# Edge sums over nodes: own slot ranges for the columns of a batch, with a shared rest, and a new order of work

## What was changed

In the 64 slots that a group of nodes has in a batch, column 0 and column 1 of the batch have 12 of their own, column 2 and column 3 have 11, and 18 are shared by what is left over. The slots of one column over all groups lie beside each other, so a column touches two tiles of its own range and the two tiles with the shared one: 16 products a batch, and one-hots of 512 columns where they had 896. The ranks are computed per column, with the leftovers of earlier columns added, and VectorE masks them out of PSUM and turns them into slots. A slot tile is loaded back in 8 transfers of 11 to 18 rows where it was one of 128. The products over receivers (`sum_windows`) move from behind all slot products of a chunk to behind those of the first batch, and the order of VectorE and ScalarE in a chunk follows. The number of chunks and columns in each stage stays.

```diff
+HOMES = (12, 12, 11, 11)
+SHARED = SLOTS - sum(HOMES)
+HOME_AT = [SLOT_GROUPS * sum(HOMES[:k]) for k in range(MINI + 1)]
+SHARED_TILE = HOME_AT[MINI] // P
+HOME_TILES = 2
+COLUMN_TILES = [[HOME_AT[k] // P + a for a in range(HOME_TILES)] + list(range(SHARED_TILE, NODE_PAIRS)) for k in range(MINI)]
+COLUMN_SLOTS = len(COLUMN_TILES[0]) * P
+HOME_FIRST = [HOME_AT[k] - P * COLUMN_TILES[k][0] for k in range(MINI)]
+SHARED_FIRST = HOME_TILES * P + HOME_AT[MINI] - SHARED_TILE * P
+TILE_COLUMNS = [[(k, tiles.index(t)) for k, tiles in enumerate(COLUMN_TILES) if t in tiles] for t in range(NODE_PAIRS)]
+RUNS = [(HOME_AT[k], HOMES[k], sum(HOMES[:k])) for k in range(MINI)] + [(HOME_AT[MINI], SHARED, sum(HOMES))]
...
+            slot_rows = slot_tab.rearrange("g p w -> (g p) w")
+
+            def load_tiles(g, p, a, z):
+
+                lo = PART_FROM[p]
+                for first, rows, to in RUNS:
+                    for h in range(2):
+                        at = first + rows * (2 * g + h)
+                        e.dma_start(slots_in[p % RING][SLOTS * h + to:SLOTS * h + to + rows, a - lo:z - lo, :].rearrange("p t w -> p (t w)"),
+                                    slot_rows[at:at + rows, a * SLOT_W:z * SLOT_W]).then_inc(s_slot_in[p % RING], 16)
+
             def load_part(g, p):
 
-                lo, hi = PART_FROM[p:p + 2]
-                e.dma_start(slots_in[p % RING][:, 0:hi - lo, :].rearrange("p t w -> p (t w)"),
-                            slot_tab[bass.ds(g, 1), :, lo * SLOT_W:hi * SLOT_W].rearrange("g p w -> p (g w)")
-                            ).then_inc(s_slot_in[p % RING], 16)
+                load_tiles(g, p, *PART_FROM[p:p + 2])
...
+            def sharing_chunk(c, i, b, mode, s):
+                split_hi(i + b, c + 1, 1 - b)
+                payload_quad(c, b, mode, 0)
+                put_nodes(s + 1, 1 - b)
+                slots(i, s, b, range(0, ROUNDS))
+                split_mid(c + 1, 1 - b)
+                slots(i, s, b, range(ROUNDS, CHUNK_ROUNDS))
...
+            def mask_ranks(n):
+
+                for k in range(MINI):
+                    for a, (g, w) in enumerate(RANK_BANKS):
+                        e.wait_ge(s_ranks, len(RANK_BANKS) * (MINI * n + k) + a + 1)
+                        e.tensor_tensor(place[:, k, g:g + w, :].rearrange("p g t -> p (g t)"),
+                                        psum[:, 4 + a, 0:w * BATCH_TILES],
+                                        in_group[:, k, g:g + w, :].rearrange("p g t -> p (g t)"), ALU.mult).then_inc(s_masked, 1)
...
+                step(e.tensor_copy(flat[0], ps_found))
+                e.tensor_scalar(flat[1], flat[0], SLOTS - 1, None, ALU.bitwise_and)
+                step(e.tensor_scalar(flat[2], flat[0], SLOTS.bit_length() - 1, None, ALU.arith_shift_right))
+                for k in range(MINI):
+                    h = HOMES[k]
+                    e.tensor_scalar(beyond[:, k, :], rank_i[:, k, :], h - 0.5, None, ALU.is_gt)
+                    e.scalar_tensor_tensor(at_home[:, k, :], group[:, k, :], float(h), rank_i[:, k, :], ALU.mult, ALU.add)
+                    last = e.scalar_tensor_tensor(shared[:, k, :], group[:, k, :], float(SHARED - h), taken_i[:, k, :],
+                                                  ALU.mult, ALU.add)
+                step(last)
+                for k in range(MINI):
+                    last = e.scalar_tensor_tensor(past_home[:, k, :], shared[:, k, :],
+                                                  float(SHARED_FIRST - HOME_FIRST[k] - SHARED), beyond[:, k, :], ALU.add, ALU.mult)
+                step(last)
+                for k in range(MINI):
+                    last = e.scalar_tensor_tensor(by_chunk[:, k, :, :], at_home[:, k, :].rearrange("p (c m) -> p c m", m=MINIS),
+                                                  float(HOME_FIRST[k] - HOMES[k]),
+                                                  past_home[:, k, :].rearrange("p (c m) -> p c m", m=MINIS), ALU.add, ALU.add)
+                step(last)
+                assert steps[0] == PRE_SLOTS[n], (n, steps)
...
+                step(in_groups(0, range(11, SLOT_GROUPS)))
                 for n in range(BATCHES_OF_RANKS):
-                    step(in_groups(n, range(11 if n == 0 else 1, SLOT_GROUPS)))
                     step(e.tensor_tensor(in_group[:, :, :, :], from_group[:, :, 0:SLOT_GROUPS, :], from_group[:, :, 1:, :],
                                          ALU.subtract))
-                    for k in range(MINI - 1):
-                        step(e.tensor_tensor(before[:, k + 1, :, :], before[:, k, :, :], in_group[:, k, :, :], ALU.add))
-                    if n > 0:
-                        e.wait_ge(s_totals, n)
-                    step(e.tensor_tensor(counts[:, :, :], before[:, MINI - 1, :, :], in_group[:, MINI - 1, :, :], ALU.add))
                     assert steps[0] == PRE_GROUPS[n], (n, steps)
                     nodes_of(n)
                     if n == 1:
                         assert steps[0] == PRE_NODES, steps
-
-                        e.wait_ge(s_totals, 2)
-                        step(e.tensor_reduce(fullest[0:BATCH_TILES, :], ps_totals, AX.X, ALU.max))
-                        step(e.tensor_scalar(over[0:BATCH_TILES, :], fullest[0:BATCH_TILES, :].to_broadcast([BATCH_TILES, 2]),
-                                             SLOTS + 0.5, None, ALU.is_gt))
+                    surplus_of(n)
+                    if n == 1:
+                        step(e.tensor_scalar(over[0:BATCH_TILES, :], fullest[0:BATCH_TILES, :], SHARED + 0.5, None, ALU.is_gt))
                         assert steps[0] == PRE_OVER, steps
-
-                    e.wait_ge(s_first, len(RANK_PIECES) * (n + 1))
-                    step(e.tensor_tensor(place[:, :, :, :].rearrange("p k g t -> p k (g t)"),
-                                         before[:, :, :, :].rearrange("p k g t -> p k (g t)"),
-                                         first_slot[:, :, :].rearrange("p (a g) t -> p a (g t)", a=1).to_broadcast(
-                                             [P, MINI, RANKS]), ALU.add))
-                    assert steps[0] == PRE_PLACES[n], (n, steps)
-                    for k in range(MINI):
-                        step(e.tensor_tensor(place[:, k, :, :], place[:, k, :, :], in_group[:, k, :, :], ALU.mult))
+                    mask_ranks(n)
+                    if n == 0:
+                        e.wait_ge(s_group, 1)
+                        in_groups(1, range(1, SLOT_GROUPS))
+                    slots_of(n)
...
-                to_slots(s, 1, range(MINI))
-                to_slots(s, 2, (0, 1))
+                to_slots(s, 1, (0, 1, 2))
+                add_window(c, b, ats, 0)
+                split_rest(c + 1, 1 - b)
+                to_slots(s, 1, (3,))
+                to_slots(s, 2, (0,))
                 targets(c, b, c, mode)
-                split_rest(c + 1, 1 - b)
-                add_window(c, b, ats, 0)
-                to_slots(s, 2, (2,))
+                to_slots(s, 2, (1, 2, 3))
+                if not no_more:
+                    to_slots(s + 1, 0, (0, 1))
                 add_window(c, b, ats, 1)
-                to_slots(s, 2, (3,))
-                if not no_more:
-                    to_slots(s + 1, 0, (0,))
                 split_lo(c + 1, 1 - b)
                 if not no_more:
-                    to_slots(s + 1, 0, (1, 2, 3))
+                    to_slots(s + 1, 0, (2, 3))
...
+                    for k in range(MINI):
+                        for g in range(SLOT_GROUPS):
+                            last = e.matmul(ps_counts[n][:, k, g, :], in_group[:, k, g, :], ones_bf[:, 0:2], start=True, stop=True)
+                    last.then_inc(s_counts, 1)
...
+                    for k in range(MINI):
+                        for a, (g, w) in enumerate(RANK_BANKS):
+                            turn = len(RANK_BANKS) * (MINI * n + k) + a
+                            if turn >= len(RANK_BANKS):
+                                e.wait_ge(s_masked, turn - len(RANK_BANKS) + 1)
+                            for j in range(w):
+                                last = e.matmul(ps_ranks[a][j], above_bf[:, :], in_group[:, k, g + j, :], start=True, stop=(k == 0))
+                                if k > 0:
+                                    last = e.matmul(ps_ranks[a][j], earlier_bf[0:BATCH_TILES, k, g + j:g + j + 1].to_broadcast([BATCH_TILES, P]),
+                                                    ident_64[0:BATCH_TILES, 0:BATCH_TILES], start=False, stop=True)
+                            last.then_inc(s_ranks, 1)
+                        if k > 0:
+                            found(n, k - 1)
+                    found(n, MINI - 1).then_inc(s_placed, 1)
...
-                    for k in range(MINI):
-                        last = e.matmul(ps_share[r % BANKS][:, o:o + SLOT_W], to_slot[m][:, k, g * P:(g + 1) * P],
-                                        parts[b][:, SHARE_FROM + MINI * m + k, 1:], start=(k == 0), stop=(k == MINI - 1))
```

(80 more changed lines are left out.)

126 lines of the change are left out of this document (54 added, 72 removed).

## What the kernel has to compute

```python
x, src, dst, edge_attr = inputs  # (6250, 64) f32, (200000,) i32 twice (dst sorted), (200000, 64) f32
W1 (192, 256), b1 (256,), W2 (256, 64), b2 (64,)  # f32
in_agg = jax.ops.segment_sum(edge_attr, dst, num_segments=6250)
out_agg = jax.ops.segment_sum(edge_attr, src, num_segments=6250)
to_updater = jnp.concatenate([in_agg, out_agg, x], axis=1)
h = jax.nn.relu(to_updater @ W1 + b1)
y = x + (h @ W2 + b2)
out = (y - mean(y)) / sqrt(var(y) + 1e-5)   # over the 64 features of a node
```

## The kernel as it stood

| | before |
|---|---|
| median of 3 runs | 1435.12 us (1433.09 to 1439.75) |
| profiled execution, its own time | 1437.18 us |
| its span in the trace | 1435.4 us |
| busy TensorE / VectorE / ScalarE / GpSimd | 94% / 94% / 70% / 81% of the span |
| slot products (L1580) | 6552, 587.8 us busy |
| indirect adds (L711) | 628, 1125.4 us busy |

### One profiled run, no edit

One profiled execution on the slowest core, in us unless ns is written; L12 is line 12 of the kernel. 1 busy time (PEld: TensorE's weight loads), 2 busy tenths in 40 slices (PEclk: granted clock), 3 DMA queues, 4 the chain that ended last, 5 costly groups with the idle time before them and its releaser, 6 DMA issues.

```text
span 1435.4 us, 63740 instructions
## 1 busy us (share of the span) xinstructions
PE 1349.2 (94%) x23675; PEld 1055.8 (74%) x23675; DVE 1350.9 (94%) x3463; ACT 1009.8 (70%) x2185; POOL 1158.8 (81%) x663
## 2 busy tenths in 40 slices
PE   3559999999999999999999899999999999999896
PEld 2349999999999999999999566666666666665443
DVE  6989999999999999999998999999999999998586
ACT  6428887888888888887777666776776667676343
POOL 3888888888888888888888788888888888888633
PEclk9969999999999999999999999999999999999898
DMA  9327777777777787778889777777767777767441
GB/s 299 46 15 190 189 190 189 195 197 196 194 194 194 194 195 191 189 190 216 218 215 219 186 186 197 183 188 178 189 173 182 188 179 201 166 162 174 95 129 46
DMA packets 216557, 255.41 MB, mean 178 GB/s; under 512 B 99251, under 2 KB 179220, under 8 KB 216214
## 3 DMA queue, kind: packets, MB, share of 16 engines
q1 hardware_dynamic: 123880, 223.88, 49.1%
q0 software_dynamic: 92384, 28.77, 22.3%
q10 hardware_dynamic: 144, 0.67, 0.2%
HBM read 143.18 MB, written 110.08 MB: 176 GB/s over the span
## 4 chain that ended last, share of the span: by engine, by line
PE 40%; POOL 24%; DMA 15%; issue 13%; DVE 6%; DVEq 1%; ACT 0%; SPq 0%; POOLq 0%; ACTq 0%
PE psum L1580 25%; POOL out_tables L711 24%; DMA out_tables<-payload,target 14%; PE psum L1603 4%; PE psum L1557 3%; PE psum L1776 1%; PE psum L1643 1%; PE psum L1564 1%; PE psum L1641 1%; PE psum L1767 1%; PE psum L1788 1%; DMA rows_i<-in_dst 1%; DVE from_group L1072 1%; DVE to_slot L1194 1%; DVE same L1260 1%
## 5 line engine op out<-in xcount | busy, mean ns | idle before, releaser
L711 POOL DMA_INDIRECT out_tables<-payload,target x628 | 1125.4, 1792 | 210.3 <-issue 182.4
L1580 PE MATMUL psum<-parts,to_slot 128*128 128x194 bf16 x6552 | 587.8, 247 | 1.6 <-ACT slots_out L806 1.6
L1580 PEld LDWEIGHTS psum<-parts,to_slot 128*128 128x128 bf16 x6552 | 553.5, 98 | 18.6 <-issue 2.9
L1603 PE MATMUL psum<-to_node,slots_in 64*64 64x448 bf16 x9828 | 482.2, 351 | 4.5 <-DVE to_node L1233 4.0
L1603 PEld LDWEIGHTS psum<-to_node,slots_in 64*64 64x64 bf16 x9828 | 283.9, 107 | 180.9 <-issue 7.4
L806 ACT ACTIVATE slots_out<-psum 128x388 bf16<-128x388 f32 (+1 forms) x936 | 367.0, 473 | 54.6 <-PE psum L1580 46.9
L1194 DVE TENSOR_SCALAR to_slot<-iota_h,slot 128x896 bf16<-128x896 f16 x936 | 380.6, 459 | 0.1
L1233 DVE TENSOR_SCALAR to_node<-iota_h,slot_rel 128x448 bf16<-128x448 f16 x819 | 269.3, 347 | 0.5 <-PE psum L1603 0.3
L1233 DVE TENSOR_SCALAR to_node<-iota_rows,slot_rel 128x448 bf16<-128x448 f16 x546 | 236.5, 433 | 0.0
L867 ACT ACTIVATE to_node<-apart 128x448 bf16<-128x448 bf16 x273 | 149.1, 573 | 67.0 <-PE psum L1603 65.7
L830 ACT ACTIVATE payload<-psum 128x256 f32<-128x256 f32 x157 | 60.5, 385 | 184.5 <-PE psum L1643 170.0
(11 more groups left out here) (127 smaller groups left out, 781.5 us busy)
## 6 DMA issues: line engine op xcount, KB each, us to landing
slot_tiles<-slots_out SPq DMA_DIRECT2D x78, 1018.5 KB
feat<-in_edge_attr SPq DMA_DIRECT2D x195, 256.0 KB
slots_in<-slot_tiles SPq DMA_DIRECT2D x40, 970.0 KB
slots_in<-slot_tiles SPq DMA_DIRECT2D x40, 921.5 KB
out_tables<-payload,target POOLq DMA_INDIRECT x628
out_tables<-zeros POOLq DMA_DIRECT2D x4, 1600.0 KB
feat<-out_tables SPq DMA_DIRECT2D x48, 128.0 KB, 2.4
slots_in<-slot_tiles SPq DMA_DIRECT2D x14, 242.5 KB
```

Of the source, the lines that this page charges most:

```text
L711: e.indirect_dma_start(out_tab, at, payload[b][:, t, :], None, element_offset=k * TABLE_ROWS * D, compute_op=ALU.add).then_inc(s_tab[k], 16)
L1580: last = e.matmul(ps_share[r % BANKS][:, o:o + SLOT_W], to_slot[m][:, k, g * P:(g + 1) * P], parts[b][:, SHARE_FROM + MINI * m + k, 1:], s ...
L1603: return e.matmul(ps_groups[g % 2][h][cols, 0:HOT], slots_in[p % RING][rows, j - PART_FROM[p], D * k:D * (k + 1)], to_node[rows, node_buf( ...
```

## A guess before measuring

TensorE, with VectorE as full, was taken to bound the 78 middle chunks, GpSimd's indirect adds next. 1435 - 51 (middle chunks) + 4 (ranks, loads) is about 1388 us; predicted 1387 us, range 1352 to 1422 us.

## Timing with the edit

Change in run time: +6.0%.

The changed kernel takes 1528.45 us (median of 10 runs, 1507.99 to 1550.96) where the kernel before takes 1435.25 us: ratio 1.0602, 95% interval 1.0558 to 1.0647. The prediction was 1387 us. (One number ahead of the prediction was wrong: a part of a slot tile is loaded in ten transfers, five runs of rows for each half, not in eight.)

A forecast was written before the change was run, and what follows sets the result against it.

The forecast's parts named there:

- What bounds the middle chunks: Stage of 78 middle chunks: less TensorE and VectorE work brings 8.79 us a chunk to 8.1 to 8.2, 51 us less.
- the limit named: Middle chunks: GpSimd's four indirect adds a chunk as next limit, shortened by less VectorE work but not to the floor.
- floors of 7.4 and 7.7 us: Middle chunks: four shortest adds with gaps take 7.4 us; an add's wait for the landing four before plus one issue, 7.7.
- The loads: Slot tiles loaded in eight transfers, in a stage that TensorE bounds: 0 to 2 us added.
- The ranks: Ranks: long VectorE passes traded for masked PSUM reads and many small operations, more small TensorE products: 3 us longer.
- The strongest rival in the prediction: Middle chunks: GpSimd's adds already set 8.79 us and don't shorten; ranks and loads cost 10 us more: 1445 us; slower 0.05.

## Looking back

### Why the prediction of 1387 us was wrong

The main cause of the slowdown is how the slot tiles are loaded back. In the last 18 chunks, where the computation is unchanged, the changed kernel spends 623.0 us for 560.6 us. With the ten transfers of 11 to 18 neighbouring rows put back to one of 128 rows, and nothing else (the rows then don't return to their groups, the bytes are the same), the stage takes 556.4 us and the kernel 1456 us for 1528 us; with the ten transfers put into the kernel before, and nothing else, the stage goes from 560.6 to 642.4 us and that kernel from 1435 us to 1564 us.

1. *What bounds the middle chunks.* The prediction read that TensorE has no gap in the 8.79 us of a chunk and VectorE hardly one, that the change takes 3.2 us and 1.6 us from them, and that the four indirect adds of GpSimd come next at 8.1 to 8.2 us. The kernel before with only the products and one-hot columns left out shows 8.14 us a chunk, 635 us for 686 us. So the size of the gain, 51 us, was right for the shorter work taken alone, and the limit named is the one seen: GpSimd idled no more than the 1.30 us between its adds, which shrank from 7.54 to 6.84 us a chunk. In part this is luck, as 8.1 to 8.2 us was a choice between floors of 7.4 and 7.7 us and the 8.79 us of before, and one term was off: a one-hot, put at 0.27 us, took 0.33 us, and VectorE, put at 7.1 us a chunk, was busy 7.8 us, nearly all of it.

2. *The new order of work.* This step failed. The prediction carried the gain over to the changed kernel and never costed the new order on TensorE, VectorE and ScalarE, though the change has it. The changed kernel ran its middle chunks at 8.98 us. With each part of a slot tile loaded in one transfer they took 8.99 us; with that and the order of before they fell to 8.29 us, and the kernel from 1456 us to 1411 us. That the order costs this is shown; how it does so is read from the traces. Of the 0.70 us, 0.23 us are longer adds: with one transfer a part and the new order 45 of 312 took over 2.3 us, with the old order 11 (changed kernel 53, kernel before 7). The other 0.47 us are idle time of GpSimd, chiefly for landings and for VectorE's targets. In the changed kernel ScalarE waited 75.2 us of 400 for GpSimd, up to 7.0 us at a time (1.1 us in the same 400 us before); VectorE's targets waited 53.3 us and TensorE's slot products 62.1 us for ScalarE. The even pace is lost: the chunks take between 7.5 and 11.8 us. The page "SBUF — State Buffer" of the Trainium skill (the section "SBUF: two separate sides") describes an exclusive lock between a GpSimd operation that reads SBUF and a VectorE operation with two SBUF inputs, which goes to the one that starts first, for its whole operation. The traces agree with it: an add that began under a VectorE pass of 3.57 us took 3.39 us and ended 1.43 us after the pass, while one that began 0.25 us ahead of the same pass took 1.55 us.

3. *The loads.* This step failed by the most. The prediction gave the split loads 0 to 2 us, since they "go into a stage that TensorE bounds". But that stage shares its DMA engines: they were busy 73% of the time from 800 to 1340 us, and GpSimd's adds need them too. The adds of that stage landed after 6.93 us for 4.67 us, GpSimd waited 88.0 us for landings (6.1 us before), VectorE 69.1 us for slot tiles, and TensorE, busy throughout before (539 of 540 us), got gaps (568 of 620 us). The number of transfers is not the mechanism in that stage: eight transfers of 16 neighbouring rows in the kernel before cost 60 us there, eight of each eighth row 3 us, with the same packets and bytes. A packet of 7,372 bytes took 0.357 us in the 128-row load, 0.395 us with each eighth row, 0.636 us with 16 neighbours. So it is the neighbourhood of the rows that costs. Whether it does so in SBUF, where they are written, or in HBM, where they are read, stays open, as rows eight apart are spread on both sides. The page "SBUF — State Buffer" of the Trainium skill, in its section on the DMA port swizzle, says that DMA bandwidth depends on how many of 16 SBUF ports the partitions reach, and gives a map by which 16 neighbours reach 4, each eighth row 8 and 128 rows all 16. The order of the three packet times agrees with that; no run here shows a port.

4. *Engines in use.* A second count fits as well, but is not what decided. In the hardware queue the changed kernel has 8,144 more packets of 4 bytes than the kernel before (15,480 for 7,336). The page "DMA: Bandwidth & Descriptors" of the Trainium skill, section "Why a DMA increments its semaphore by 16 and not by 1", says that a transfer uses the largest number of engines up to 16 that divides its rows, each of which posts one increment: 12, 11 and 9 for 12, 11 and 18 rows. For 880 transfers with 11 engines on average, less the 96 of 16 before, that makes 9,680 - 1,536 = 8,144, which is the number measured. The kernel before with eight transfers of 16 rows, which engage all 16 by the same count (10,752 more packets, 768 times 16 less 1,536), was still slow: 620.1 us in the last stage, where the ten uneven transfers made it 642.4 us. So the uneven engines alone don't explain the loss; how much of the ten transfers' cost they carry beside the neighbouring rows stays open.

5. *The ranks.* This term was too small. Put at 3 us, they cost 11.8 us: the first add of a middle chunk starts at 117.5 us for 105.8 us, behind 19.04 us in which GpSimd had nothing to do. TensorE's small products, of which 112 take 11 us in a row while VectorE waits for them, are part of that; the rest was not taken apart. The three terms compare so: middle stage -51 predicted, +14.6 measured; ranks +3, +11.8; loads up to +2, +62.4.

6. *The way to the other side.* The strongest rival in the prediction, at 1445 us, had GpSimd's adds as the true limit of the middle stage, and as adds that don't shorten. They fill the chunk of the kernel before (7.54 us and 1.26 us of gaps), and whether they or TensorE set the 8.79 us is not shown. But with fewer products and one-hot columns alone they did shorten, from a mean of 1.89 us to 1.71 us. The loss came from a stage that the rival charged with a few microseconds at most. The lower TensorE clock of the changed kernel in the middle stage (0.92 granted on average for 1.00, from 200 to 600 us) came with TensorE's gaps and isn't the cause of the loss in the last 18 chunks: with each part loaded in one transfer it was as low (0.91) in the middle stage, and the last 18 chunks were as fast as before. What it costs the middle stage itself no run separates; TensorE stood idle there 107 of 400 us.

### What to carry to other kernels

A load that is cut from 128 rows into runs of a few neighbouring rows can slow everything else that uses the DMA engines, even at equal bytes. Look at who else needs them in that stage, and if a load must be cut, try rows that lie apart. Where several engines are within a few per cent of the same period, first measure the shorter work alone and then the new order alone; here the first gave 51 us and the second took 55 us in the stage. Count what a queue of transfers on one issuing engine delays behind it.

### What the runs showed of the hardware that was not expected

- Packets of 7,372 bytes from HBM to SBUF took 0.357 us as part of a transfer of 128 rows, 0.395 us in transfers of 16 rows eight apart, and 0.636 us in transfers of 16 neighbouring rows.
- Slower loads showed up in other DMAs too: the indirect adds' landing went from 4.67 us to between 6.90 and 7.41 us in the three kernels with short transfers of neighbouring rows, and was 4.32 us with spread ones.
- Sixteen transfers issued in a row held SyncE's queue for 11.19 us, 0.70 us each, ten for 5.49 us, 0.55 us each.
- An indirect add takes 1.55 us beside an idle VectorE. Begun under a VectorE pass of 3.6 us it took 3.39 us and 4.99 us and ended 1.4 to 1.5 us after the pass.
- One took 2.90 us beside five operations that followed each other closely, none longer than 1.22 us.
